# Two small products of the feed-forward part placed in other slots, and the attention output moved to the bank of the transposed probabilities, which are now turned ahead of the value product

## The diff under test

Four pieces move. On TensorE the turned probabilities of group `s - 4` come ahead of the value product of group `s`, and ScalarE evicts them ahead of the values. The attention output goes to bank 6, where the turned probabilities were, so that the turned probabilities wait for the output of the group before and the value product waits for its own last eviction alone. The first gate product moves from `late` to `early` of the same slot (1). The bias product, one for each layer, moves from `late` of slot 7 to `early` of slot 0, and VectorE's use of it moves one slot on.

```diff
@@ ScalarE, body
-                n = s
-                if group(n):
-                    act.wait_ge(S["s_v"], n + 1)
-                    if n >= VALUE_RING:
-                        wait_windows(act, n - VALUE_RING)
-                    act.activation(v[:, n % VALUE_RING].rearrange("p t n -> p (t n)"), PS[:, 2, :], ACT.Copy).then_inc(S["v_set"], 1)
                 n = s - 4
                 if group(n):
                     act.wait_ge(S["pt_mm"], n + 1)
...
                     last.then_inc(S["pT_set"], 1)
+                n = s
+                if group(n):
+                    act.wait_ge(S["s_v"], n + 1)
+                    if n >= VALUE_RING:
+                        wait_windows(act, n - VALUE_RING)
+                    act.activation(v[:, n % VALUE_RING].rearrange("p t n -> p (t n)"), PS[:, 2, :], ACT.Copy).then_inc(S["v_set"], 1)
...
-                    act.activation(oT[:, i % 2, 2 * g:2 * g + 2, 1:N + 1], PS[:, 2, :].rearrange("p (a n) -> p a n", a=PR), ACT.Copy).then_inc(S["o_set"], 1)
+                    act.activation(oT[:, i % 2, 2 * g:2 * g + 2, 1:N + 1], PS[:, 6, :].rearrange("p (a n) -> p a n", a=PR), ACT.Copy).then_inc(S["o_set"], 1)
@@ VectorE, body
                     dve.reciprocal(rinv[:, k, :], rsum[:, k, :]).then_inc(S["inv_set"], 1)
+                j = pair(s, 16)
                 if j is not None and j % 4 == 0:
                     l = j // 4
                     dve.wait_ge(S["f_bias_mm"], l + 1)
@@ TensorE, early
+                j = pair(s, 16)
+                if j is not None and j % 4 == 0:
+                    l = j // 4
+                    pe.wait_ge(S["f_n2"], j + 1)
+                    pe.wait_ge(S["ld_w1"], 16 * (l + 1))
+                    for half in range(2):
+                        for c, (c0, n) in enumerate(FCH):
+                            k = 3 * half + c
+                            last = pe.matmul(PS[0:n, 7, k:k + 1], w1[:, half * FI + c0:half * FI + c0 + n],
+                                             vec_all[:, l * NVEC + 1:l * NVEC + 2], start=True, stop=True)
+                    last.then_inc(S["f_bias_mm"], 1)
+                p = pair(s, 17)
+                if p is not None:
+                    gate(p, 0)
@@ TensorE, late
                 p = pair(s, 17)
                 if p is not None:
-                    gate(p, 0)
                     gate(p, 1)
...
-                j = pair(s, 15)
-                if j is not None and j % 4 == 0:
...
-                    last.then_inc(S["f_bias_mm"], 1)
@@ TensorE, body
+                n = s - WINDOW_LAG
+                if group(n):
+                    pe.wait_ge(S["pn_set"], n + 1)
+                    wait(pe, "o_set", n)
+                    for h in range(HG):
+                        last = pe.transpose(PS[:, 6, h * P:(h + 1) * P], pr[:, n % 2, h].rearrange("p t k -> p (t k)"), ident[:, :])
+                    last.then_inc(S["pt_mm"], 1)
                 n = s
                 if group(n):
-                    if n < WINDOW_LAG:
-                        wait(pe, "v_set", n)
-                    wait(pe, "o_set", n - WINDOW_LAG)
+                    wait(pe, "v_set", n)
                     for t in range(TT):
...
                     last.then_inc(S["s_v"], 1)
-                n = s - WINDOW_LAG
-                if group(n):
-                    pe.wait_ge(S["pn_set"], n + 1)
-                    wait(pe, "pT_set", n)
-                    for h in range(HG):
-                        last = pe.transpose(PS[:, 6, h * P:(h + 1) * P], pr[:, n % 2, h].rearrange("p t k -> p (t k)"), ident[:, :])
-                    last.then_inc(S["pt_mm"], 1)
...
                     pe.wait_ge(S["pT_set"], n + 1)
-                    pe.wait_ge(S["v_set"], min(GROUPS, s + 1))
                     wait_windows(pe, n)
-                    out2 = PS[:, 2, :].rearrange("p (a t n) -> p a t n", a=PR, t=TT)
+                    out2 = PS[:, 6, :].rearrange("p (a t n) -> p a t n", a=PR, t=TT)
```

## The program it belongs to

```python
def attn_layer(x, Wqkv, qs, ksc, Wo):
    q, k, v = heads(x @ Wqkv)                  # 16 heads of 64
    q = rotary(l2norm(q) * qs)
    k = rotary_inverse(l2norm(k) * ksc)
    sim = einsum(windows(q), look_back(k)) * 8, masked
    out = einsum(softmax(sim), look_back(v))
    return out @ Wo

def ffn_layer(x, g, bln, W1, b1, W2, b2):
    xn = (x - mean) / sqrt(var + 1e-05) * g + bln
    a, gate = split(xn @ W1 + b1)
    return a * gelu(gate) @ W2 + b2

for i in range(6):
    x = attn_layer(shift_tokens(x), ...) + x
    x = ffn_layer(shift_tokens(x), ...) + x
```

## Where the time went without the edit

| what | before |
|---|---|
| median of 3 runs | 2080.49 us (2076.37 to 2100.19) |
| the profiled execution, its own time | 2075.7 us |
| its span | 2073.9 us |
| PE busy | 1853.2 us, 89% |
| ACT busy | 1460.8 us, 70% |
| DVE busy | 1434.7 us, 69% |
| POOL busy | 1379.0 us, 66% |
| granted TensorE clock, mean | 0.958 |

### Profiler output for the unedited kernel

One profiled execution on the slowest core, in us unless ns is written; L12 is line 12 of the kernel. 1 busy time (PEld: TensorE's weight loads), 2 busy tenths in 40 slices (PEclk: granted clock), 3 DMA queues, 4 the chain that ended last, 5 costly groups with the idle time before them and its releaser, 6 DMA issues. The chain is left out here.

```text
span 2073.9 us, 55084 instructions
## 1 busy us (share of the span) xinstructions
PE 1853.2 (89%) x20890; PEld 1320.6 (64%) x21082; DVE 1434.7 (69%) x2253; ACT 1460.8 (70%) x2832; POOL 1379.0 (66%) x1877
## 2 busy tenths in 40 slices
PE   7999986888989899898889898998988999999986
PEld 2434445766666666766667676766667766777663
DVE  4433327778787777777787777778777777777773
ACT  2433346777878778787777878787887878786873
POOL 3222118868777777777677777778777777776770
PEclk9966689999999999999999999999999999999999
DMA  4100003222223322232222232222222222232220
GB/s 108 33 4 9 5 5 70 69 58 64 63 63 73 77 53 63 66 72 68 61 65 59 63 75 72 59 63 62 69 65 58 58 55 59 67 71 50 59 58 21
DMA packets 155268, 118.85 MB, mean 57 GB/s; under 512 B 41706, under 2 KB 153982, under 8 KB 155006
## 3 DMA queue, kind: packets, MB, share of 16 engines
q1 hardware_dynamic: 155006, 115.31, 23.8%
HBM read 18.72 MB, written 1.05 MB: 10 GB/s over the span
## 5 line engine op out<-in xcount | busy, mean ns | idle before, releaser
L460 POOL TENSOR_TENSOR arena<-arena 128x1024 f32<-128x1024 f32 x192 | 455.2, 2371 | 145.9 <-DVE arena L862 145.9
L489 POOL TENSOR_TENSOR arena<-arena,rn 128x512 f32<-128x512 f32 x384 | 393.2, 1045 | 26.0 <-issue 0.8
L468 POOL TENSOR_TENSOR arena<-arena,rinv 128x512 f32<-128x512 f32 x192 | 200.6, 1045 | 177.2 <-DVE rinv L900 173.4
L622 ACT ACTIVATE arena<-PS 128x512 f32<-128x512 f32 x384 | 220.7, 596 | 136.1 <-PE PS L1196 131.8
L855 DVE TENSOR_TENSOR arena<-PS,rot 128x512 f32<-128x512 f32 x384 | 247.2, 685 | 61.8 <-ACT arena L622 60.3
L1238 PEld LDWEIGHTS PS<-arena 128*64 128x64 f32 x6144 | 200.5, 138 | 123.7 <-ACT arena L640 65.3
L1238 PE MATMUL PS<-arena 128*64 128x64 f32 x6144 | 217.6, 224 | 47.1 <-ACT arena L640 47.0
L919 DVE TENSOR_REDUCE rmx<-PS 128x8 f32<-128x512 f32 x192 | 129.6, 675 | 187.7 <-PE PS L1253 187.7
L1253 PE MATMUL PS<-arena 128*32 128x128 f32 x6144 | 212.6, 280 | 50.1 <-issue 30.4
L640 ACT ACTIVATE arena<-PS 64x512 f32<-64x512 f32 x384 | 225.4, 587 | 28.6 <-PE PS L1219 26.3
L862 DVE TENSOR_TENSOR arena<-PS,rot 128x512 f32<-128x512 f32 x384 | 245.5, 681 | 0.0
(11 more groups left out here) (154 smaller groups left out, 3874.9 us busy)
## 6 DMA issues: line engine op xcount, KB each, us to landing
arena<-arena SPq DMA_DIRECT2D x1152, 64.0 KB, 2.0
arena<-arena SPq DMA_DIRECT2D x576, 32.0 KB, 1.9
w_raw<-in_L_ffn_Wqkv SPq DMA_DIRECT2D x48, 192.0 KB, 2.6
wo<-in_L_ffn_Wo SPq DMA_DIRECT2D x6, 512.0 KB, 4.4
w<-in_L_ffn_W SPq DMA_DIRECT2D x6, 341.0 KB, 3.5
xs<-arena SPq DMA_DIRECT2D x2, 512.0 KB, 6.7
result<-x_tok SPq DMA_DIRECT2D x4, 256.0 KB, 2.8
x_tok<-in_L_attn_x SPq DMA_DIRECT2D x1, 896.0 KB, 5.4
```

Source lines behind the costliest of these rows:

```text
L460: pool.tensor_tensor(t1[:, k, :], t1[:, k, :], t2, ALU.add).then_inc(S["add_set"], 1)
L468: pool.tensor_tensor(p2, p2, rinv[:, n % 2, :].unsqueeze(2).to_broadcast([P, TT * HG, 2 * WIN]), ALU.mult).then_inc(S["pn_set"], 1)
L489: pool.tensor_tensor(dst, src, norm.to_broadcast([P, TT, HG, DH]), ALU.mult).then_inc(S["qn_set"], 1)
L622: act.activation(sq[:, t * 512:(t + 1) * 512], PS[:, t, :], ACT.Square).then_inc(S["sq_set"], 1)
```

## Forecast, written ahead of the run

No engine alone was taken to bound the eight-slot round; the limit passes from engine to engine. Slot 0's loss of 19 us, less 7 for the bias product and 2 for the rest, gave 10 us slower: 2090 us, range 2060 to 2106.

## On the chip

The edit cost 0.86% of the run time.

| what | before | after |
|---|---|---|
| median of 20 runs | 2078.22 us (2052.01 to 2100.19) | 2089.35 us (2079.58 to 2110.55) |
| the profiled execution, its own time | 2075.7 us | 2089.15 us |
| its span | 2073.9 us | 2087.3 us |
| PE busy | 1853.2 us | 1900.5 us |
| ACT busy | 1460.8 us | 1449.0 us |

The ratio is 1.0086 with a 95% interval of 1.0058 to 1.0115: the kernel became slower by a little under one per cent. The two PE figures can't be compared: the trace of before has no record of the mask product that opens the scores in each of the 192 slots (20890 matmuls recorded against 21082), so its 1853.2 us are too low.

What follows compares the result with a forecast made beforehand.

Steps and rivals of the forecast that it cites:

- the value product's place in one slot of eight: Slot 0: the value product, 0.80 us, now runs behind TensorE's wait for GpSimd's probabilities; 24 rounds lose 19 us.
- the removed wait: Slots 1 and 7: attention output's 37.0 us wait for the turned probabilities' eviction nearly all goes; little reaches the end.
- the saving end in slot 4: Slot 1's saving runs into slot 4, where TensorE already stands 1.45 us for VectorE's low half of the state.
- What slot 7 saved: Slot 7's saving meets VectorE's long list there, which releases slot 0; no size of its own given.
- the rival: TensorE sets the pace: 37 us and 11 us return whole against 19 us, about 2052 us; faster over 1%: 0.18.
- The 2 us that the prediction took for the rest: Gain counted for the rest of the change, beside the bias product: 2 us over the whole kernel.
- the bias product, taken as 7 us gained: Bias product's wait, 2.2 us in each of five layers; 1.1 us in six layers, 7 us, counted as gained.

## Afterwards

### Why the prediction was right, and which of its terms were not

The forecast was 2090 us, 10 us slower; 20 runs gave 2089.35 us, 11 us above before in the medians and 0.86% in the ratio. The direction and the main cause were right. The closeness of the number is partly luck, as two terms were off in opposite directions. Below, a plain round is eight slots without the bias product at full clock, and the 22 rounds are those from the start of slot 8 to the start of slot 184 in the trace of each kernel, one execution each.

The main cause of the slowdown is the value product's place in one slot of eight. There TensorE waits for GpSimd's probabilities, and work that used to run ahead of the wait now runs behind it. This was predicted as 0.80 us a round; the slot grew from 10.98 to 11.70 us. With the old order put back in this slot alone, it fell to 10.99 us and the kernel took 2056.4 us instead of 2089.35.

That the removed wait would bring next to nothing was right too. TensorE's wait for the eviction of the turned probabilities fell from 37.0 to 7.2 us, and slot 1 became 0.96 us shorter. The prediction had the saving end in slot 4, in the wait for VectorE's low half of the state; it ended a slot after it was made, in a new wait of 1.05 us for ScalarE's turned queries, and slot 2 grew by 0.95 us. ScalarE behind it was the right engine: with its two table loads of 1.28 us left out, slot 2 takes 7.75 us with and without the change and slot 1 keeps its saving. What slot 7 saved was lost, as predicted: it takes 7.33 us before and after, and also where its wait is put back. Part of the saving goes within the slot to a new wait of 0.55 us for ScalarE's turned keys, and the slot still ends when VectorE has the low half of the state: the next one starts 0.16 us behind TensorE's last work before and 0.17 us after, both times released by VectorE. So the rival, that TensorE sets the pace and both removed waits come back whole for about 2052 us, falls. The 2 us that the prediction took for the rest didn't come either: slots 1 to 7 together take 60.10 us after and 60.03 us before.

The step that failed in size is the bias product, taken as 7 us gained in six layers. With the change's two products moved and the old order in slot 0, the 22 rounds take 14.0 us less than before although a plain round is 0.09 us longer (2.0 us), so the move is worth about 16 us, 2.7 a layer. The prediction counted half of the wait of 2.2 us, and not that the clock fell to 0.50 behind it, so that the scores and the next query-key products ran at half speed as well. That clock is most of the 16 us: before, 30.7 us of the 22 rounds went at 0.50 behind the bias product, and with the products moved and the old order in slot 0 none did. In the changed kernel 23.9 us at half clock lost 11.1 us, and at that rate 30.7 us lose 14 us, an estimate.

What the prediction lacked is that clock in the new slot 0: seven stretches at half clock, 11.1 us, after the wait there grew from 1.24 to 1.98 us. With the wait back at 1.26 us there was none. The terms then add up over the 22 rounds: 22 x 0.79 = 17.4 us of plain rounds, 11.1 of clock, less 16 of bias, make 12.5 us; measured were 1588.3 - 1576.5 = 11.8 us. In the changed kernel the bias move thus shows no gain: with the bias product put back in slot 7, that kernel took 2084.46 us, a ratio to before of 1.0076 against 1.0086, and its clock stood at 0.50 for 27.3 us of the 22 rounds against 23.9.

The Trainium skill, TensorE: Matmul & The Clock Gate, section on HAM oscillation, tells of a kernel whose groups of matmuls wait for DMA in between: over each such gap the engine's clock drops to half, and the next group starts slow, every single time. The traces agree that a gap can do this: 0.50 behind the 1.98 us wait in seven rounds, and none behind that wait in the four traces in which it is 1.24 to 1.27 us. They don't agree on every time: the wait is as long in the other rounds of the changed kernel, and with the bias product in slot 7 only 1 of 30 waits of that length was followed by a fall. Why those seven, stays open.

### What to carry to other kernels

In an engine that works through its list in order, put independent work ahead of a wait, not behind it, and check this at the slot where the awaited piece comes latest; a reorder that was nearly free in seven slots (0.09 us together) lost 0.72 us in the eighth. Before counting a removed wait as time, look for the next engine that is already full behind it, and test that by taking load off that engine. Here waits of TensorE cost more than their length, so read the granted clock behind the longest waits before and after a change.

### What the runs showed of the hardware

- The clock's answer to a wait is uneven: the same gap (1.97 us in one round, 1.96 in the next) was followed by a granted clock of 0.50 in one and 1.00 in the other. Of 72 such waits (1.96 to 1.98 us) in four traces 18 were followed by a fall, 17 of them among the 42 in kernels with the bias product in slot 0. A fall cost slot 0 about 1.6 us.
- A table load of ScalarE took 1.28 us, and the next instruction started 0.01 us after it (1248.87 + 1.28 to 1250.16); it started itself 0.02 us after the one before it. The Trainium skill, ScalarE: Activation LUTs, section on what a table load costs, gives about 1283 ns for the load and about 1380 ns for a drain. The trace agrees on the load and shows no drain here.
- Shortening and lengthening of single slots repeat to about 0.02 us over the plain rounds of one execution and across executions, while whole times of the kernel before range over 48 us. The slots told the kernel with the new order and bank alone from the kernel before, which the times, 2088.61 against 2076.43 us, left open.
